# Layer 0's three projections as three fp32r passes of high and low parts instead of plain fp32

## The chip, the cores and the metric

The kernel runs on one core of a Trainium2 chip. The metric is the time of one execution on the device in microseconds (us); a kernel's time is the median of its runs. One more execution was recorded by the hardware profiler, and all views of the trace come from that one.

## The reference

Two graph layers on `x` (8 batches, 2048 nodes, 128 features) with one sparse symmetric adjacency `adj` (2048 x 2048). Layer 0 normalises and rectifies, takes Chebyshev hops with `adj` (both hop matrices are `adj`), and multiplies the five stacked results with `Theta1`:

```python
h = jnp.maximum(_layernorm(x), 0.0)
xs = [h] + _cheb_hops(h, adj, 2) + _cheb_hops(h, adj, 2)
x = x + relu(stack(xs) @ Theta1 + bias)
```

A hop is `x1 = einsum('bnf,nw->bwf', h, adj)`, the second is `2 * hop(x1) - h`. Layer 1 normalises again and is an attention layer: `h @ w`, two scores per node, a leaky rectifier, a softmax over the neighbours that `adj` has, and the weighted sum, added to `x`.

## The kernel before

Layer 0 is turned round: since the feature product and the node product commute, `h` of a node tile is first projected with three 128 x 128 matrices (`t_cat`, lines 1094 to 1101: Z2 for the second hop, Z1 for the first, Z0 for none), and the hops are then done on the projections as `Z0 + adj (Z1 + adj Z2)`. The large products with `adj` (14 of them, by a scheme that saves products) take their inputs apart into a high part of type fp32r and a low part that is the difference, and form hi*hi + hi*lo + lo*hi: three fp32r passes over 512 columns (lines 1243 to 1245). The projections themselves are plain fp32.

**The order of the work** is written out by hand in slots `s`, and each engine runs through the same slots in order. One slot of a product is one `chunk(s)`: 12 passes of 512 columns on TensorE (PE). During slots -2 to 29 each slot also takes one job `j = s + 2` of 32: a node tile of four batches. Per slot PE does, in this order, `chunk(s)`, `transposes(j+1)` (four 128 x 128 transposes of the next job's `h` into PSUM bank 4, line 1171), and `project_a(j)` (12 products of 128 x 128 with 128 columns, line 1184, into banks 5, 6 and 7). The load of a pass's stationary operand into PE, LDWEIGHTS, is an instruction of its own in the trace, on the row PEld.

What the other engines do in a slot, in their order:

- ScalarE (ACT): `high(s+3)` makes the fp32r part of a later chunk of `adj` (line 678), `copy_ht(j)` copies the transposed tile from PSUM to `ht` (line 708), `keep_z2` and `stage_z1` of job j-1 copy Z2 and Z1 out of PSUM (lines 715 and 723), `high_part` makes the fp32r part of a factor (line 741), `normalise` writes `h` (line 699).
- VectorE (DVE): sums of products, `norms` (lines 937, 939), `low(s+3)` makes the low part of the chunk (line 863), `stage_z0(j-1)` takes Z0 out of PSUM with the bias (line 949), `low_part` (line 870), `stats_a(j+4)` (lines 921, 925). In slot -3 it makes `t_cat` (lines 1096 to 1101, counted by the semaphore `set_up`) and then `low(0)`.
- GpSimd (POOL) makes masks and sums and issues the stores of Z1 and Z0 to `z_scratch` (lines 595, 597); SyncE (SP) issues the loads.

**Waits of a job.** `transposes(j)` waits for `h`, and for `copy_ht(j-1)`, since there is one transposed tile in PSUM. `project_a(j)` waits for `copy_ht(j)` and for Z2, Z1 and Z0 of job j-1 to have left PSUM. In slot -2 PE first waits for `set_up` 5. Layer 1 then has one group of 256 products per batch (line 1262, 129 columns, plain fp32, two passes each).

Of the kernel before, what the change touches and what calls it, by code (L numbers as in the profile page):

```python
# [175 lines left out]
def layers(nc, wide, x, adj, theta, bias, gw, a_src, a_dst, z_dram, s_dram, mt_dram, x1_dram, g_dram, ds_dram, pad_dram, out):  # L176

    ctx = ExitStack()
    with ctx:  # L179
        def sb(name, shape, dt=F32):  # L180
            return ctx.enter_context(nc.sbuf_tensor(name, shape, dt))
# [17 lines left out]
        xt = sb("xt", [P, 4, HB, D])  # L199
        h = sb("h", [P, 2, W])  # L200
        ht = sb("ht", [P, 2, W])
        zin = sb("zin", [P, 2, W])
        z_st = sb("z_st", [P, 2, 2, W])
        g1 = sb("g1", [P, NT, GE])
        with nc.sbuf_tensor("mask", [P, Q, KQ * P], BF16) as mask, nc.sbuf_tensor("mask_t", [P, Q, KQ * P], BF16) as mask_t:
# [23 lines left out]
        PS_T, PS_Z2, PS_Z1, PS_Z0 = 4, 5, 6, 7  # L229
        PS_TC, PS_G = 5, (6, 7)  # L230
        second = xt[:, :, :, :].rearrange("p s b f -> p s (b f)")
        s_b = [s_b0[:, :], a_raw[:, 0:Q, :].rearrange("p q c -> p (q c)")]
# [25 lines left out]
        transposed = sem("transposed")  # L258
        ht_ready = sem("ht_ready")
        projected = sem("projected")  # L260
        z2_ready = sem("z2_ready")
# [406 lines left out]
        def _(act):  # L668
# [34 lines left out]
            def copy_ht(j, bank):  # L703

                act.wait_ge(transposed, j + 1)
                if j >= 2:
                    act.wait_ge(projected, j - 1)
                nc.scalar.activation(ht[:, j % 2, :], ps[:, bank, :], ACT.Copy).then_inc(ht_ready, 1)

            def keep_z2(j):  # L710

                half, t = job_place(j)
                tile = home(0, ("Z11", "Z21", "Z12", "Z22")[2 * half + t // TILES])[:, t % TILES, :]
                act.wait_ge(projected, j + 1)
                nc.scalar.activation(tile, ps[:, PS_Z2, :], ACT.Copy).then_inc(z2_ready, 1)

            def stage_z1(j):

                e = j % 2
                act.wait_ge(projected, j + 1)  # L720
                if j >= 2:
                    act.wait_ge(z_out[0][e], j // 2 * DMA)
                nc.scalar.activation(z_st[:, e, 0, :], ps[:, PS_Z1, :], ACT.Copy).then_inc(z1_staged, 1)

# [133 lines left out]
        def _(dve):  # L858
            def low(c):

                q = c % Q
                dve.wait_ge(hi_ready, c + 1)
                nc.vector.tensor_tensor(a_lo[:, q].rearrange("p k c -> p (k c)"), a_raw[:, c % RAW_RING, :],  # L863
                                        a_hi[:, q].rearrange("p k c -> p (k c)").bitcast(F32),
                                        ALU.subtract).then_inc(split_ready, 1)

            def low_part(n, k):
# [199 lines left out]
            for s in range(-7, LAST + NT):  # L1067
# [10 lines left out]
                if 0 <= s < LAST - 3:  # L1078
                    low(s + 3)
                for j in range(JOBS):  # L1080
                    if project_slot(j) == s - 1:
                        stage_z0(j)
# [11 lines left out]
                if s == -3:  # L1094
# [5 lines left out]
                    dve.wait_ge(set_up, 4)  # L1100
                    nc.vector.tensor_scalar(t_cat[:, 0, :], t_cat[:, 0, :], 2.0, None, ALU.mult).then_inc(set_up, 1)
                if s < 0 <= s + 3:
                    low(s + 3)
# [54 lines left out]
        def _(pe):  # L1158
            def transposes(j, bank):
# [6 lines left out]
                if j > 0:  # L1166
                    pe.wait_ge(ht_ready, j)
                if bank == PS_G[0]:
                    pe.wait_ge(g_staged, j - JOBS)
# [4 lines left out]
            def project_a(j):  # L1174

                pe.wait_ge(ht_ready, j + 1)
                if j > 0:
                    pe.wait_ge(z2_ready, j)
                    pe.wait_ge(z1_staged, j)
                    pe.wait_ge(z0_staged, j)  # L1180
                for b in range(HB):
                    h_t = ht[:, j % 2, D * b:D * (b + 1)]
                    for m, bank in enumerate((PS_Z2, PS_Z1, PS_Z0)):
                        last = nc.tensor.matmul(ps[:, bank, D * b:D * (b + 1)], h_t, t_cat[:, m, :], start=True, stop=True)  # L1184
                last.then_inc(projected, 1)
# [23 lines left out]
            def open_bank(n, m):  # L1209
# [6 lines left out]
                if before is None:  # L1216
                    if n == 2 and m == 0:
                        pe.wait_ge(set_up, 6)
                    elif n == 2 and m == 1:
                        pe.wait_ge(set_up, 7)  # L1220
                    elif n == 2 and m == 2:
# [48 lines left out]
            for s in range(-3, LAST + NT):  # L1270
                if s == -2:
                    pe.wait_ge(set_up, 5)
                if 0 <= s < LAST:
# [26 lines left out]
                if s == 29:  # L1300
                    pe.wait_ge(w_in, 3 * DMA)
                    pe.wait_ge(ht_ready, JOBS)
                    nc.tensor.transpose(ps[:, PS_T, 0:D], w_ext[:, 0:D], ident[:, :]).then_inc(w_done, 1)
                if s == 30:
                    pe.wait_ge(set_up, 6)
                    pe.wait_ge(z2_ready, JOBS)
                    nc.tensor.matmul(ps[:, PS_Z2, 0:2], w_t, a_cols, start=True, stop=True).then_inc(w_done, 1)
                if s == 208:
# [202 lines left out]
```

## Time and profile before

| | |
|---|---|
| runs | 1243.95 us (median of 3; 1243.86 to 1244.23) |
| the profiled execution | 1244.19 us |
| its span, first to last instruction | 1242.5 us |
| around the span | 1.7 us |
| PE busy | 1220.0 us, 98% |
| PEld busy | 1106.7 us, 89% |
| DVE, ACT, POOL busy | 909.6, 466.1, 382.1 us |

The span is what the views divide. A row of an instruction group gives line, engine, operation, output and inputs with shapes, the count, then busy time and the mean length of one instruction; after the bar stands the idle time of the engine just before them, and what ended it. A busy PE is not a full PE: a matmul's recorded length includes what lies in the pipeline, and neighbours overlap. For PE the distance between the starts of neighbouring instructions is what counts, and loads (PEld) have starts that follow each other in step with the matmuls. The chain that ended last holds nothing but the last half microsecond of the program here and is not used.

### The profile page before, as it was taken

The numbers are of one execution on the slowest core, as the hardware profiler recorded it, in microseconds if no ns is written. First come the engines' busy times: TensorE is split into PE (matmuls) and PEld (weight loads), VectorE is DVE, ScalarE is ACT, GpSimd is POOL, SyncE is SP. The second block draws the span as 40 slices with busy tenths as digits, with TensorE's granted clock in tenths as the row PEclk, the third lists the DMA queues.
The fourth block names the chain that finished last, engine by engine and source line by source line (L and its number), as shares of the span: only waits on it lengthen the run. The fifth ranks groups of instructions, "written<-read, shape, count | busy, mean of one in ns | idle before, by whom it ended". The sixth has DMA issues, their size and how long they took to land. (4 is left out here: it accounts for less than half of the span.)

```text
span 1242.5 us, 21893 instructions
## 1 busy us (share of the span) xinstructions
PE 1220.0 (98%) x8072; PEld 1106.7 (89%) x8072; DVE 909.6 (73%) x1506; ACT 466.1 (38%) x1031; POOL 382.1 (31%) x379
## 2 busy tenths in 40 slices
PE   5999999999999999999999999999999999999997
PEld 4999898888888888888888889999999999999997
DVE  5655567986767666966788979967778777787773
ACT  6777673333332343663345774330101010101201
POOL 4444465656554651325124344110000000000000
PEclk9999999999999999999999999999999999999999
DMA  8999997989988764749768898313123130404011
GB/s 214 250 227 220 224 282 262 314 286 183 272 292 279 249 190 153 230 158 261 191 212 283 300 317 318 118 58 126 60 77 102 34 127 9 136 0 136 0 35 34
DMA packets 216772, 224.28 MB, mean 181 GB/s; under 512 B 79792, under 2 KB 148304, under 8 KB 215664
## 3 DMA queue, kind: packets, MB, share of 16 engines
q1 hardware_dynamic: 204416, 182.04, 51.8%
q0 software_dynamic: 12272, 41.18, 9.3%
q8 instruction: 45, 0.74, 0.3%
q14 instruction: 39, 0.32, 0.1%
HBM read 147.39 MB, written 67.39 MB: 173 GB/s over the span
## 5 line engine op out<-in xcount | busy, mean ns | idle before, releaser
L1262 PE MATMUL ps<-g,wt 128*128 128x129 f32 (+1 forms) x4096 | 463.9, 276 | 0.0
L1262 PEld LDWEIGHTS ps<-g,wt 128*128 128x128 f32 x4096 | 461.2, 192 | 1.6 <-issue 0.2
L1243 PE MATMUL ps<-parts,a_hi 128*128 128x512 f32 x896 | 356.7, 398 | 0.2 <-DVE blocks L915 0.2
L1245 PE MATMUL ps<-parts,a_lo 128*128 128x512 f32 x896 | 349.6, 390 | 0.0
L1244 PE MATMUL ps<-parts,a_hi 128*128 128x512 f32 x896 | 348.6, 389 | 0.0
L863 DVE TENSOR_TENSOR a_lo<-a_raw,a_hi 128x512 fp32r<-128x512 f32 x224 | 195.7, 875 | 123.3 <-ACT a_hi L678 122.4
L678 ACT ACTIVATE a_hi<-a_raw 128x512 fp32r<-128x512 f32 x224 | 140.9, 630 | 283.7 <-PE ps L1245 283.1
L1245 PEld LDWEIGHTS ps<-parts,a_lo 128*128 128x128 f32 x896 | 168.1, 188 | 36.0
L1243 PEld LDWEIGHTS ps<-parts,a_hi 128*128 128x128 f32 x896 | 168.4, 188 | 32.8 <-DVE blocks L915 1.0
L1244 PEld LDWEIGHTS ps<-parts,a_hi 128*128 128x128 f32 x896 | 168.5, 188 | 32.6
L1012 DVE SCALAR_TENSOR_TENSOR wt<-a_raw,rq,mt 128x2048 f32<-128x2048 f32 x64 | 149.4, 2349 | 44.1 <-PE ps L1262 44.1
L1012 DVE SCALAR_TENSOR_TENSOR wt<-s_b,rq,mt 128x2048 f32<-128x2048 f32 x64 | 149.3, 2346 | 29.8 <-PE ps L1262 29.7
L588 POOL TENSOR_TENSOR blocks<-blocks,zin 128x512 f32<-128x512 f32 x64 | 91.3, 1428 | 112.8 <-DMA zin<-z_scratch 33.8
L870 DVE TENSOR_TENSOR parts<-blocks,parts 128x512 fp32r<-128x512 f32 x112 | 95.9, 857 | 40.8 <-ACT parts L741 40.8
L578 POOL TENSOR_TENSOR a_raw<-a_raw,xt 128x512 f32<-128x512 f32 x64 | 94.0, 1469 | 67.3 <-DMA xt<-sum_scratch 37.3
L699 ACT ACTIVATE h<-xt,nmr,rstd 128x128 f32<-128x128 f32 x256 | 105.3, 486 | 20.7 <-DVE nmr L939 20.2
L843 ACT ACTIVATE scaled<-ps,rden 128x128 f32<-128x128 f32 x128 | 34.0, 417 | 183.0 <-DVE rden L1034 183.0
L629 POOL DMA_DIRECT2D out<-x_t x7 | 8.2, 1178 | 285.6 <-DVE x_t L1044 238.1
L1184 PE MATMUL ps<-t_cat,ht 128*128 128x128 f32 x768 | 92.1, 277 | 2.2 <-DVE z_st L949 2.2
L1184 PEld LDWEIGHTS ps<-t_cat,ht 128*128 128x128 f32 x768 | 89.5, 194 | 2.4 <-issue 2.4
L571 POOL TENSOR_SCALAR mask<-a_raw 128x512 bf16<-128x512 f32 x48 | 76.2, 1589 | 42.2 <-DMA a_raw<-in_adj 42.0
L741 ACT ACTIVATE parts<-blocks 128x512 fp32r<-128x512 f32 x112 | 69.5, 620 | 0.0
(93 smaller groups left out, 775.9 us busy)
## 6 DMA issues: line engine op xcount, KB each, us to landing
a_raw<-in_adj SPq DMA_DIRECT2D x160, 256.0 KB, 4.0
xt<-in_x SPq DMA_DIRECT2D x64, 256.0 KB, 4.1
z_scratch<-z_st POOLq DMA_DIRECT2D x64, 256.0 KB, 3.5
zin<-z_scratch SPq DMA_DIRECT2D x64, 256.0 KB, 3.9
sum_scratch<-a_raw SPq DMA_DIRECT2D x64, 256.0 KB, 4.3
a_raw<-sum_scratch SPq DMA_DIRECT2D x64, 256.0 KB, 4.2
xt<-in_adj SPq DMA_DIRECT2D x48, 256.0 KB, 4.8
g<-g_scratch SPq DMA_DIRECT2D x8, 1040.0 KB, 7.6
```

The source lines that it names most:

```text
L578: nc.gpsimd.tensor_tensor(a_raw[:, c % RAW_RING, :], a_raw[:, c % RAW_RING, :], second[:, q, :], ALU.add if n == 5 else ALU.subtract).then ...
L588: nc.gpsimd.tensor_tensor(tile, tile, zin[:, s, :], ALU.add).then_inc(closed, 1)
L678: nc.scalar.activation(a_hi[:, q].rearrange("p k c -> p (k c)"), a_raw[:, c % RAW_RING, :], ACT.Copy).then_inc(hi_ready, 1)
L699: done = nc.scalar.activation(h[:, j % 2, D * b:D * (b + 1)], xt[:, s, b, :], ACT.Relu, bias=nmr[:, s, b:b + 1], scale=rstd[:, s, b:b + 1])
L863: nc.vector.tensor_tensor(a_lo[:, q].rearrange("p k c -> p (k c)"), a_raw[:, c % RAW_RING, :], a_hi[:, q].rearrange("p k c -> p (k c)").bi ...
L870: nc.vector.tensor_tensor(parts[:, k, 1, :], factor_tile(n, k), parts[:, k, 0, :].bitcast(F32), ALU.subtract).then_inc(part_ready, 1)
L1012: nc.vector.scalar_tensor_tensor(wt[:, u, :], s_b[e], rq[:, e, 0, bass.ds(jj * NW + u, 1)], mt[:, jj * NW + u, :], ALU.max, ALU.mult).then ...
L1184: last = nc.tensor.matmul(ps[:, bank, D * b:D * (b + 1)], h_t, t_cat[:, m, :], start=True, stop=True)
L1243: nc.tensor.matmul(acc(n, m), a_hi[:, q, mm, :], hi, start=k == 0, stop=False)
L1244: nc.tensor.matmul(acc(n, m), a_hi[:, q, mm, :], lo, start=False, stop=False)
L1245: last = nc.tensor.matmul(acc(n, m), a_lo[:, q, mm, :], hi, start=False, stop=k == TILES - 1)
L1262: last = nc.tensor.matmul(ps[:, t // PER, col:col + GC], wt[:, u, P * t:P * (t + 1)], g[e][:, jj * NW + u, 0:GC], start=opens, stop=True, ...
```

## The change

The projection's operands are split as those of the large products are: `t_cat` into `t_hi` and `t_lo` once (two more VectorE instructions over 384 columns), each transposed tile into `h_hi` (ScalarE, in place of `ht`) and `h_lo` (VectorE, a new instruction per job, reading PSUM). Per batch, 3 fp32 products of 128 columns become three fp32r passes over 256 columns (Z2 and Z1 side by side) and three over 128 columns (Z0). Z2 and Z1 lie interleaved in banks 5 and 6, so that the two copies read a strided view. The new tiles take space that later tiles (`ht`, `g1`) use. Waits: `transposes(j)` and `project_a(j)` wait for `h_lo` too, and the set-up counts are two higher.

```diff
+            def low_h(j):
+                dve.wait_ge(ht_ready, j + 1)
+                if j >= 2:
+                    dve.wait_ge(projected, j - 1)
+                nc.vector.tensor_tensor(h_lo[:, j % 2, :], ps[:, PS_T, :], h_hi[:, j % 2, :].bitcast(F32),
+                                        ALU.subtract).then_inc(ht_lo_ready, 1)
...
                 if 0 <= s < LAST - 3:
                     low(s + 3)
+                for j in range(JOBS):
+                    if project_slot(j) == s:
+                        low_h(j)
                 for j in range(JOBS):
                     if project_slot(j) == s - 1:
                         stage_z0(j)
...
                     dve.wait_ge(set_up, 4)
                     nc.vector.tensor_scalar(t_cat[:, 0, :], t_cat[:, 0, :], 2.0, None, ALU.mult).then_inc(set_up, 1)
+                    dve.wait_ge(set_up, 5)
+                    nc.vector.tensor_copy(t_hi[:, :, :], t_cat[:, :, :]).then_inc(set_up, 1)
+                    dve.wait_ge(set_up, 6)
+                    nc.vector.tensor_tensor(t_lo[:, :, :], t_cat[:, :, :], t_hi[:, :, :].bitcast(F32),
+                                            ALU.subtract).then_inc(set_up, 1)
...
                 if j > 0:
                     pe.wait_ge(ht_ready, j)
+                    pe.wait_ge(ht_lo_ready, min(j, JOBS))
...
+                pe.wait_ge(ht_lo_ready, j + 1)
                 for b in range(HB):
-                    h_t = ht[:, j % 2, D * b:D * (b + 1)]
-                    for m, bank in enumerate((PS_Z2, PS_Z1, PS_Z0)):
-                        last = nc.tensor.matmul(ps[:, bank, D * b:D * (b + 1)], h_t, t_cat[:, m, :], start=True, stop=True)
+                    hi, lo = (t[:, j % 2, D * b:D * (b + 1)] for t in (h_hi, h_lo))
+                    for z, m in ((ps[:, PS_Z2 + b // 2, 2 * D * (b % 2):2 * D * (b % 2 + 1)], slice(0, 2)),
+                                 (ps[:, PS_Z0, D * b:D * (b + 1)], slice(2, 3))):
+                        hi_t, lo_t = (t[:, m, :].rearrange("p t f -> p (t f)") for t in (t_hi, t_lo))
+                        nc.tensor.matmul(z, hi, hi_t, start=True, stop=False)
+                        nc.tensor.matmul(z, hi, lo_t, start=False, stop=False)
+                        last = nc.tensor.matmul(z, lo, hi_t, start=False, stop=True)
                 last.then_inc(projected, 1)
...
                 if s == -2:
-                    pe.wait_ge(set_up, 5)
+                    pe.wait_ge(set_up, 7)
...
                 if s == 29:
                     pe.wait_ge(w_in, 3 * DMA)
                     pe.wait_ge(ht_ready, JOBS)
+                    pe.wait_ge(ht_lo_ready, JOBS)
...
                 if s == 30:
-                    pe.wait_ge(set_up, 6)
+                    pe.wait_ge(set_up, 8)
                     pe.wait_ge(z2_ready, JOBS)
+                    pe.wait_ge(z1_staged, JOBS)
```

## Rows read from the trace of the kernel before

**Rows 1.** The page's busy times, and busy time of each engine in three stretches.

```profile
PE 1220.0 (98%) x8072; PEld 1106.7 (89%) x8072; DVE 909.6 (73%) x1506; ACT 466.1 (38%) x1031; POOL 382.1 (31%) x379
...
0.00:23.00 23.00, 8.88 (x59) 8.31 (x60) 13.24 (x68) 14.26 (x33) 8.28 (x11) 1.00 0.74 192
23.00:199.00 176.00, 176.00 (x1199) 159.34 (x1198) 104.77 (x356) 125.87 (x287) 89.83 (x98) 1.00 0.97 249
```

**Rows 2.** PE's three longest waits: engine, line, waited for, us in total, times, longest.

```profile
PE ps L1171 <- POOL ident L556: 11.2, 1, 11.2
PE ps L1184 <- DVE z_st L949: 2.2, 1, 2.2
PE ps L1171 <- ACT ht L708: 0.8, 1, 0.8
```

**Rows 3.** Instruction group of the projections' matmuls.

```profile
L1184 PE MATMUL ps<-t_cat,ht 128*128 128x128 f32 x768 | 92.1, 277 | 2.2 <-DVE z_st L949 2.2
```

**Rows 4.** Loads of PE in one job of slot 13, in order of time: start, us.

```profile
102.73 2.76 PEld L1184 LDWEIGHTS ps<-t_cat,ht 128*128 128x128 f32 x24
105.41 0.19 PEld L1243 LDWEIGHTS ps<-parts,a_hi 128*128 128x128 f32 x1
```

**Rows 5.** Loads of PE between 512-column passes: the first and the seventh.

```profile
599.96 0.19 PEld L1243 LDWEIGHTS ps<-parts,a_hi 128*128 128x128 f32 x1
...
601.32 0.19 PEld L1243 LDWEIGHTS ps<-parts,a_hi 128*128 128x128 f32 x1
```

**Rows 6.** Loads of PE about two products with only two moving columns.

```profile
201.94 0.30 PEld L1307 LDWEIGHTS ps<-g_st 128*128 128x128 f32 x2 [0.17 <-DVE g_st L1106]
202.16 0.19 PEld L1243 LDWEIGHTS ps<-parts,a_hi 128*128 128x128 f32 x1
202.27 0.19 PEld L1244 LDWEIGHTS ps<-parts,a_hi 128*128 128x128 f32 x1
...
733.54 0.19 PEld L1243 LDWEIGHTS ps<-parts,a_hi 128*128 128x128 f32 x1
733.65 0.19 PEld L1244 LDWEIGHTS ps<-parts,a_hi 128*128 128x128 f32 x1
```

**Rows 7.** Loads of PE in layer 1, whose fp32 passes have 129 columns.

```profile
789.86 2.31 PEld L1262 LDWEIGHTS ps<-g,wt 128*128 128x128 f32 x20
```

**Rows 8.** Instruction groups that price the new VectorE and ScalarE work.

```profile
L904 DVE TENSOR_TENSOR blocks<-ps,blocks 128x512 f32<-128x512 f32 x16 | 9.9, 678 | 0.0
L863 DVE TENSOR_TENSOR a_lo<-a_raw,a_hi 128x512 fp32r<-128x512 f32 x224 | 195.7, 875 | 123.3 <-ACT a_hi L678 122.4
```

**Rows 9.** The start in order of time: start, us, what.

```profile
12.15 0.60 DVE L1101 TENSOR_SCALAR t_cat<-t_cat 128x128 f32<-128x128 f32 x1
12.29 0.68 DVE L863 TENSOR_TENSOR a_lo<-a_raw,a_hi 128x512 fp32r<-128x512 f32 x1
...
13.05 0.72 PEld L1171 LDWEIGHTS ps<-ident,h 128*128 128x128 f32 x4 [1.15 <-DVE t_cat L1101]
13.10 0.36 DVE L939 SCALAR_TENSOR_TENSOR nmr<-mv,rstd 128x4 f32<-128x4 f32 x1
...
13.75 3.92 PEld L1184 LDWEIGHTS ps<-t_cat,ht 128*128 128x128 f32 x24
...
18.40 0.59 ACT L723 ACTIVATE z_st<-ps 128x512 f32<-128x512 f32 x1
...
20.42 2.75 PEld L1184 LDWEIGHTS ps<-t_cat,ht 128*128 128x128 f32 x24 [2.36 <-issue]
```

**Rows 10.** Two slots in order of time: VectorE's low part, PE's next transposes, slot 13 then 26.

```profile
105.27 0.69 DVE L863 TENSOR_TENSOR a_lo<-a_raw,a_hi 128x512 fp32r<-128x512 f32 x1
...
108.30 0.60 PE L1171 MATMUL ps<-ident,h 128*128 128x128 f32 x4
...
177.38 0.68 DVE L863 TENSOR_TENSOR a_lo<-a_raw,a_hi 128x512 fp32r<-128x512 f32 x1
...
178.86 0.60 PE L1171 MATMUL ps<-ident,h 128*128 128x128 f32 x4
```

More of the change, by code:

```diff
@@ L200, in layers @@
         h = sb("h", [P, 2, W])
+        with nc.sbuf_tensor("t_hi", [P, 3, D], F32R) as t_hi, nc.sbuf_tensor("t_lo", [P, 3, D], F32R) as t_lo:
+            pass
         ht = sb("ht", [P, 2, W])
@@ L203, in layers @@
         z_st = sb("z_st", [P, 2, 2, W])
+        with nc.sbuf_tensor("h_hi", [P, 2, W], F32R) as h_hi, nc.sbuf_tensor("h_lo", [P, 2, W], F32R) as h_lo:
+            pass
         g1 = sb("g1", [P, NT, GE])
@@ L230, in layers @@
         PS_TC, PS_G = 5, (6, 7)
+        z21 = ps[:, PS_Z2:PS_Z2 + 2, :].rearrange("p a (b t f) -> p a b t f", b=2, t=2)
         second = xt[:, :, :, :].rearrange("p s b f -> p s (b f)")
@@ L259, in layers @@
         ht_ready = sem("ht_ready")
+        ht_lo_ready = sem("ht_lo_ready")
         projected = sem("projected")
@@ L707, in copy_ht @@
                     act.wait_ge(projected, j - 1)
-                nc.scalar.activation(ht[:, j % 2, :], ps[:, bank, :], ACT.Copy).then_inc(ht_ready, 1)
+                to = h_hi if j < JOBS else ht
+                nc.scalar.activation(to[:, j % 2, :], ps[:, bank, :], ACT.Copy).then_inc(ht_ready, 1)
             def keep_z2(j):
@@ L714, in keep_z2 @@
                 act.wait_ge(projected, j + 1)
-                nc.scalar.activation(tile, ps[:, PS_Z2, :], ACT.Copy).then_inc(z2_ready, 1)
+                nc.scalar.activation(tile.rearrange("p (a b f) -> p a b f", a=2, b=2), z21[:, :, :, 0, :], ACT.Copy).then_inc(z2_ready, 1)
             def stage_z1(j):
@@ L722, in stage_z1 @@
                     act.wait_ge(z_out[0][e], j // 2 * DMA)
-                nc.scalar.activation(z_st[:, e, 0, :], ps[:, PS_Z1, :], ACT.Copy).then_inc(z1_staged, 1)
+                nc.scalar.activation(z_st[:, e, 0, :].rearrange("p (a b f) -> p a b f", a=2, b=2), z21[:, :, :, 1, :], ACT.Copy).then_inc(z1_staged, 1)
             def high_part(n, k):
@@ L1217, in open_bank @@
                     if n == 2 and m == 0:
-                        pe.wait_ge(set_up, 6)
+                        pe.wait_ge(set_up, 8)
                     elif n == 2 and m == 1:
-                        pe.wait_ge(set_up, 7)
+                        pe.wait_ge(set_up, 9)
                     elif n == 2 and m == 2:
@@ L1302, in _ @@
                     pe.wait_ge(ht_ready, JOBS)
+                    pe.wait_ge(ht_lo_ready, JOBS)
                     nc.tensor.transpose(ps[:, PS_T, 0:D], w_ext[:, 0:D], ident[:, :]).then_inc(w_done, 1)
                 if s == 30:
-                    pe.wait_ge(set_up, 6)
+                    pe.wait_ge(set_up, 8)
                     pe.wait_ge(z2_ready, JOBS)
+                    pe.wait_ge(z1_staged, JOBS)
                     nc.tensor.matmul(ps[:, PS_Z2, 0:2], w_t, a_cols, start=True, stop=True).then_inc(w_done, 1)
```

## The prediction, made before the changed kernel was run

> **What bounds the kernel now.** I read the page's busy times first, then the busy times by stretch, PE's waits, the group of the projections, and then single loads in order of time, since with a full PE the question is what one pass costs. The reader should see that PE is never without an instruction from 23 to 199 us, the stretch of the projections, while DVE, ACT and POOL are busy for 60, 72 and 51% of it [rows 1]. PE waits only at the start, 11.2 us for the identity, 2.2 us for Z0 of the first job, 0.8 us for the first transposed tile [rows 2]. So whatever is added to or taken from PE's sequence, and every delay of its start, reaches the end in full; work on another engine counts only where it comes too late for PE.
>
> **What one pass costs.** Line 1184 has 768 matmuls in the trace for 32 x 12 products: each plain fp32 product is two passes, 24 per job [rows 3]. The 24 loads of a job begin at 102.73 us and the next chunk's load at 105.41 us [rows 4]: 2.68 / 24 = 0.1117 us per pass. The 512-column fp32r passes follow each other at (601.32 - 599.96) / 6 = 0.2267 us [rows 5]. What sets the 0.1117 us? Two rows say that it is the load of the 128 x 128 operand and not the columns. After a product of two columns, which streams next to nothing, two fp32r loads follow each other by 0.11 us, at 202.16 and 202.27 us, and by 0.11 us at 733.54 and 733.65 us [rows 6]. And passes of 129 columns come at (2.31 - 0.19) / 19 = 0.1116 us, no slower than 128 [rows 7]. An fp32r load is thus as long as an fp32 load, and a short pass cannot be shorter than the load of the one behind it.
>
> **The change, part by part.**
>
> *PE, the number of passes.* Removed: per batch 3 products of two passes, 6 loads. Added: 3 passes of 256 and 3 of 128 columns, 6 loads. A job has 24 passes before and after. The columns are fewer, but they were not the price.
>
> *PE, the 128-column passes (12 a job).* No row has an fp32r pass this short. Load-bound they cost 0.1117 us, with 0.110 us as the lower end (the three loads from 201.94 to 202.27 us [rows 6]): a saving of at most 12 x 32 x 0.0017 = 0.6 us. I take 0.1117 us, no change. The far ends, 0.057 us (a quarter of the 512-column pass) and 0.223 us (two passes), are the rivals below.
>
> *PE, the 256-column passes (12 a job).* Again no row. At the 2.4 GHz level 0.2267 us are 544 cycles for 512 columns, one a cycle and 32 over. If the 32 belong to the pass, 256 columns take 288 cycles or 0.120 us; if they grow with the columns, 0.1133 us; the load alone gives 0.1117 us. In the short passes nothing grows with a column [rows 7], so I take the fixed extra, 0.120 us: 12 x 32 x (0.120 - 0.1117) = +3.2 us. With the other ends it is +0.6 or 0.
>
> The Trainium skill (TensorE: Matmul & The Clock Gate, Back-to-back issue gap) gives about 81 ns as the sustained spacing of load and matmul pairs at 128 columns; no run here shows it, and the fp32 passes are at 112 ns. With that figure for the 128-column passes, my estimate of the sum would fall by 384 x 0.031 = 11.8 us, and the change would be a gain.
>
> *VectorE, h_lo.* 32 new instructions of 128 x 512 from PSUM and SBUF. Nearest rows: 0.678 us for a difference from PSUM, 0.875 us on average for an fp32r low part, delays by POOL included [rows 8]. I take 0.69 us: 22 us in all, on an engine with 71 us idle in the stretch [rows 1]. On DVE, Z0 of the job before, the factors' low part, and the statistics stand behind it; PE waits for the first two. `transposes(j+1)` waits for it. In an ordinary slot `low` ends at 105.96 us, `h_lo` would end at 106.65 us, and PE comes to the transposes at 108.30 us [rows 10]: 1.6 us to spare. The tightest of the slots 0 to 28 is 26, where `low` ends at 178.06 us, `h_lo` at 178.75 us, and PE comes at 178.86 us; Z0 behind it then ends some 0.1 us after PE wants it. Price 0.1 us; 0 to 1 us if three or four slots turn tight. Without that cover it would be 32 x 0.7 = 22 us.
>
> *ScalarE.* `h_hi` in place of `ht`, and Z2 and Z1 read with a stride: same number and size, taken at 0, since ACT has 50 us idle in the stretch [rows 1] and hands PE nothing late there [rows 2]. A copy takes 0.59 us [rows 9]; were the three a tenth longer and ACT the bound, that would be 32 x 0.18 = 6 us.
>
> *The added waits of PE* are met early after the start, as the slots above show; the last, in slot 30, asks for Z1 of the last job: the projections end with the stretch at 199 us, a Z1 copy is done 1.3 us after (below), and PE loads the product behind that wait at 201.94 us [rows 6]. No DMA is added or moved; the stores of Z1 and Z0 wait for the same copies.
>
> *The start.* `t_hi` and `t_lo` (384 columns each) wait in turn for the full end of line 1101, 12.75 us [rows 9], and stand ahead of `low(0)`, `norms(2)` and `h_lo(0)` on DVE. Bounds for the two together: 0.3 us (line 1101 let the next instruction start after 0.14 us [rows 9]) and 1.75 us (two of 0.875 us [rows 8]); I take 1.0 us, nearest to three quarters of a 0.68 us low part each. Then `low(0)` runs from 13.8 to 14.5 us, `norms(2)` ends at 15.0 us (0.49 us behind it as before, 12.97 and 13.46 us [rows 9]), `h_lo(0)` at 15.7 us. The second transposes wait for that: 15.75 instead of 13.05 us [rows 9], 2.7 us late. The first projections end 2.7 us late too, their loads at 20.4 us in place of 17.7 us. Z1 of job 0 was staged 1.3 us after that, at 18.99 us [rows 9]; so 21.7 us, and `project_a(1)`, which began at 20.42 us, begins then: +1.3 us. The remaining 1.4 us are covered by 2.36 us in which PE waited for Z0 anyway [rows 9]. Ends: 0.3 us with short instructions, +2.0 us with long ones. The first 24 loads took 3.92 us and the second 2.75 us [rows 9], so PE starts at a lower pace, although the granted clock over 0 to 23 us reads 1.00 [rows 1]; the longer gap ahead of them can add that 1.2 us once more: +3.2 us at most.
>
> *Sum:* 0 + 3.2 + 0.1 + 1.3 = +4.6 us on the profiled execution's 1244.19 us (span 1242.5 and 1.7 around it), which stood 0.24 us above the median of the runs: 1248.5 us. A measurement of this kernel can tell about 0.2%, 2.5 us, from no change; the forecast is +0.37%, not far beyond it.
>
> **The rivals.**
>
> *A. Short fp32r passes cost double.* The program may run a 128-column fp32r product as it runs an fp32 one, in two passes or at their price, so that the change does for Z0 not what it says. For it: 0.223 us is what a 128-column product costs in line 1184 now. Against it: 512 columns of fp32r cost no more than that, 0.2267 us. Price: 12 x 32 x 0.1117 = +42.9 us, 1291 us. It decides from the first job, on the group of the projections.
>
> *B. Passes go by their columns.* If the loads hid behind the passes, 4608 columns a job at 0.2267 / 512 us would take 2.04 us in place of 2.68 us: -0.64 x 32 = -20.5 us, with the start 1224.8 us. With the figure of the Trainium skill's section it would be in between, about 1234 us by my estimate. It decides where a load under 0.1 us is seen. Against it: the loads 0.11 us apart in [rows 6], with nothing to hide behind.
>
> *C. No difference.* The 256-column passes cost the load, or 0.1133 us, the short ones save up to 0.6 us, and the start loses 0.3 to 1.3 us: -0.3 to +2.0 us, 1243.6 to 1246 us. Against it only the 32 extra cycles. It has the mechanism of the forecast; one term is smaller.
>
> *D. VectorE becomes the late one.* `h_lo` waits for ACT's copy, and DVE loses its lead. For it: slot 26. Against it: 40% idle. Each slot that is late by 0.3 us in all 32 would give +10 us, 1258 us.
>
> **How the numbers follow.** The forecast (loads bind, the wide passes cost a little more, the start loses a little) gets 0.53, C 0.27, A 0.10, B 0.07, D 0.03. Faster by more than 0.2% is B alone: 0.07. Within 0.2% is C: 0.27. Slower are the forecast, A and D: 0.66. The range runs from 1243.6 us (C at its lower end) to 1251.4 us (3.2 us for the start, 3.2 us for the wide passes, 1 us for tight slots); outside are A, B and D, 0.20.
>
> **What would show it.** Right: in the new trace still 24 loads a job, 0.112 us apart behind 128-column passes and 0.113 to 0.120 us behind 256-column ones, a job of some 2.7 to 2.8 us, the second job's loads beginning near 21.7 us where they began at 20.42 us, DVE near 72% in the stretch. Wrong: loads about 0.07 us apart (B), 36 passes a job or a gap of 0.22 us at Z0's (A), PE waiting for `h_lo` in many slots (D), or a second job that does not move.

## The result, and the profile after

The changed kernel takes 1248.33 us, the median of 10 runs (1246.54 to 1252.58), beside 1243.84 us for the kernel before on the same chip (10 runs, 1243.50 to 1244.34): a ratio of 1.0041, with a 95% interval of 1.0032 to 1.0049. It is slower by 4.5 us. The forecast was 1248.5 us. The profiled execution took 1251.98 us (span 1250.3), one of the three longest of the ten, so its start shows more of a loss than the median has; this matters below.

First the busy times of the page and the stretch from 23 to 199 us (columns as in [rows 1]):

```profile
PE 1227.2 (98%) x8072; PEld 1113.6 (89%) x8072; DVE 930.3 (74%) x1540; ACT 466.2 (37%) x1031; POOL 380.0 (30%) x379
...
23.00:199.00 176.00, 176.00 (x1163) 159.72 (x1164) 120.01 (x390) 126.32 (x290) 84.33 (x95) 1.00 0.89 233
```

PE has as many matmuls as before (8072) and is still never idle in the stretch. DVE went from 60% to 68% of it (120.01 of 176 us); the prediction said near 72%. The 29 `h_lo` in it take 19.8 us; the rest of DVE's work in the stretch is 4.6 us less than before, 2.3 us of it in the low parts of the chunks (30 of 688 ns instead of 31 of 737).

PE's three longest waits (columns as in [rows 2]):

```profile
PE ps L1195 <- POOL ident L562: 10.7, 1, 10.7
PE ps L1195 <- DVE h_lo L879: 3.6, 1, 3.6
PE ps L1211 <- ACT z_st L730: 0.5, 1, 0.5
```

The new one is 3.6 us, once, for the low part of the first tile. The 2.2 us for Z0 of the first job are gone; PE comes later there and waits only 0.5 us, for ACT's copy of Z1. No other wait for `h_lo` is long enough to stand here.

The groups that the change made, by form (columns as in [rows 3]):

```profile
L1213 PE MATMUL ps<-t_hi,h_lo 128*128 128x128 f32 x128 | 36.1, 282 | 0.0
...
L879 DVE TENSOR_TENSOR h_lo<-ps,h_hi 128x512 fp32r<-128x512 f32 x32 | 21.8, 682 | 1.9 <-ACT h_hi L715 1.9
```

There is one matmul record for each of the 32 x 4 products on a line: a 128-column fp32r product is one pass, not two. `h_lo` costs 0.682 us (0.69 us was taken). Durations of overlapping matmuls are not their price; the spacing of the loads is, as in [rows 4]. One job at full pace, PE's loads in order of time:

```profile
32.26 0.19 PEld L1211 LDWEIGHTS ps<-t_hi,h_hi 128*128 128x128 f32 x1
32.37 0.19 PEld L1212 LDWEIGHTS ps<-t_lo,h_hi 128*128 128x128 f32 x1
32.49 0.19 PEld L1213 LDWEIGHTS ps<-t_hi,h_lo 128*128 128x128 f32 x1
32.61 0.19 PEld L1211 LDWEIGHTS ps<-t_hi,h_hi 128*128 128x128 f32 x1
32.73 0.19 PEld L1212 LDWEIGHTS ps<-t_lo,h_hi 128*128 128x128 f32 x1
32.83 0.19 PEld L1213 LDWEIGHTS ps<-t_hi,h_lo 128*128 128x128 f32 x1
32.95 0.19 PEld L1211 LDWEIGHTS ps<-t_hi,h_hi 128*128 128x128 f32 x1
33.06 0.19 PEld L1212 LDWEIGHTS ps<-t_lo,h_hi 128*128 128x128 f32 x1
...
35.01 0.19 PEld L1272 LDWEIGHTS ps<-parts,a_hi 128*128 128x128 f32 x1
```

In this trace the load for a pass begins with the pass ahead of it, or up to 0.05 us behind that pass's start (loads of line 1213 at 45.04 and 45.39 us, matmuls of line 1212 at 45.04 and 45.34 us), so a spacing shows the price of an earlier pass. The pattern repeats every six loads: three spacings of some 0.12 us, three of some 0.11 us. Over jobs 2 to 29 the means are 0.1185 us and 0.1102 us for passes of 256 and of 128 columns. The job above takes 35.01 - 32.26 = 2.75 us, the mean of these jobs is 2.744 us, and before it was 2.68 us [rows 4]. That is +0.065 us a job, some 2 us over 32 jobs.

The start, VectorE first, then PE's loads (to be set beside [rows 9]):

```profile
12.29 0.69 DVE L1121 CAST t_hi<-t_cat 128x384 fp32r<-128x384 f32 x1
13.01 0.56 DVE L1123 TENSOR_TENSOR t_lo<-t_cat,t_hi 128x384 fp32r<-128x384 f32 x1
13.49 0.68 DVE L870 TENSOR_TENSOR a_lo<-a_raw,a_hi 128x512 fp32r<-128x512 f32 x1
...
14.58 0.68 DVE L879 TENSOR_TENSOR h_lo<-ps,h_hi 128x512 fp32r<-128x512 f32 x1
```

```profile
15.37 0.71 PEld L1195 LDWEIGHTS ps<-ident,h 128*128 128x128 f32 x4 [3.97 <-issue]
16.07 0.34 PEld L1211 LDWEIGHTS ps<-t_hi,h_hi 128*128 128x128 f32 x1
...
22.80 0.29 PEld L1211 LDWEIGHTS ps<-t_hi,h_hi 128*128 128x128 f32 x1 [0.83 <-issue]
...
27.88 0.33 PEld L1272 LDWEIGHTS ps<-parts,a_hi 128*128 128x128 f32 x1
28.09 0.33 PEld L1273 LDWEIGHTS ps<-parts,a_hi 128*128 128x128 f32 x1
28.52 0.33 PEld L1274 LDWEIGHTS ps<-parts,a_lo 128*128 128x128 f32 x1
...
30.55 0.19 PEld L1273 LDWEIGHTS ps<-parts,a_hi 128*128 128x128 f32 x1
30.77 0.19 PEld L1274 LDWEIGHTS ps<-parts,a_lo 128*128 128x128 f32 x1
```

The chain on DVE is the one that was written down: `t_hi`, `t_lo`, `low(0)`, the statistics, `h_lo(0)`, with its end at 15.26 us (15.7 was predicted) and the second transposes at 15.37 us instead of 13.05 [rows 9]. From the end of `t_cat` (line 1101 before, 1119 now) to the end of `h_lo(0)` it takes 3.01 us, where 15.7 - 12.75 = 2.95 us was predicted; `t_cat` itself ended 0.5 us sooner in this execution. But job 1's loads begin at 22.80 us, not at 21.7, and the first chunk's at 27.88 us where they began at 23.10 in the kernel before. The reader should look at the second column. Loads that start on the faster pace are listed with 0.19 us, here they have 0.33 us, and the 512-column passes of the chunk stand (28.52 - 28.09) = 0.43 us apart, later 0.22 us. Of PE's two levels (1.2 and 2.4 GHz), this is the lower one in all of job 0, in all of job 1 and in more than half of the first chunk; the faster pace comes at 30.4 us. I call the two *half pace* and *full pace*, and read them from the spacing, as the granted clock of the stretch reads 1.00. In the kernel before, full pace came at about 16.2 us, within the fp32 passes of job 0.

So the loss has two parts, one per slot and one at the start; a section behind the experiments puts them together from several executions.

### The profile page after: what moved, and what is told of

Read it like the earlier page. It is cut to its first block and busy times, and to the rows that moved or that the text cites. A ratio compares the mean times of both kernels' runs of the same rounds, so it can differ in the third digit from the quotient of the medians.

```text
span 1250.3 us, 21971 instructions
## 1 busy us (share of the span) xinstructions
PE 1227.2 (98%) x8072; PEld 1113.6 (89%) x8072; DVE 930.3 (74%) x1540; ACT 466.2 (37%) x1031; POOL 380.0 (30%) x379
## 5 line engine op out<-in xcount | busy, mean ns | idle before, releaser
L870 DVE TENSOR_TENSOR a_lo<-a_raw,a_hi 128x512 fp32r<-128x512 f32 x224 | 190.8, 854 | 123.1 <-ACT a_hi L684 122.1
L1027 DVE SCALAR_TENSOR_TENSOR wt<-s_b,rq,mt 128x2048 f32<-128x2048 f32 x64 | 149.3, 2346 | 29.8 <-PE ps L1291 29.7
L885 DVE TENSOR_TENSOR parts<-blocks,parts 128x512 fp32r<-128x512 f32 x112 | 104.7, 934 | 37.6 <-ACT parts L748 37.6
L705 ACT ACTIVATE h<-xt,nmr,rstd 128x128 f32<-128x128 f32 x256 | 105.2, 486 | 22.1 <-DVE nmr L954 21.7
L1211 PE MATMUL ps<-t_hi,h_hi 128*128 128x256 f32 (+1 forms) x256 | 74.0, 289 | 0.5 <-ACT z_st L730 0.5
L1212 PE MATMUL ps<-t_lo,h_hi 128*128 128x256 f32 (+1 forms) x256 | 73.1, 286 | 0.0
L1213 PE MATMUL ps<-t_hi,h_lo 128*128 128x256 f32 (+1 forms) x256 | 72.9, 285 | 0.0
```

The lines of the kernel that those rows point to most:

```text
L705: done = nc.scalar.activation(h[:, j % 2, D * b:D * (b + 1)], xt[:, s, b, :], ACT.Relu, bias=nmr[:, s, b:b + 1], scale=rstd[:, s, b:b + 1])
L885: nc.vector.tensor_tensor(parts[:, k, 1, :], factor_tile(n, k), parts[:, k, 0, :].bitcast(F32), ALU.subtract).then_inc(part_ready, 1)
L1027: nc.vector.scalar_tensor_tensor(wt[:, u, :], s_b[e], rq[:, e, 0, bass.ds(jj * NW + u, 1)], mt[:, jj * NW + u, :], ALU.max, ALU.mult).then ...
L1211: nc.tensor.matmul(z, hi, hi_t, start=True, stop=False)
```

## The experiments

The theory was the prediction's: loads set the price of a short pass, a 256-column pass costs a little more, and the start loses by the chain through `h_lo(0)`. The rivals were that short fp32r passes go by their columns, and that the extra wait for DVE costs something in each slot. A third question came with the trace: what the half pace at the start costs, and whether it is in every execution.

**The changed kernel once more.** No edit.

> The changed kernel once more, one look, to see the start of another execution. If the loss is 1.9 us of longer slots plus a start that depends on when PE comes to its full pace, the slots are again 5.93 us, and whatever differs from the first look's 1251.98 us lies ahead of the first full-pace pass (it was at 30.2 us there; a run of 1247 us should show it some 4 us of lost time earlier). If the spread of 6 us comes from the slots or from later stages, the start is the same and the slots differ.

It took 1247.09 us. The slot is the same (5.93 us), the start is not; the first loads of job 1 and of the first chunk:

```profile
21.40 0.19 PEld L1211 LDWEIGHTS ps<-t_hi,h_hi 128*128 128x128 f32 x1 [0.36 <-issue]
...
24.14 0.19 PEld L1272 LDWEIGHTS ps<-parts,a_hi 128*128 128x128 f32 x1
```

Full pace came at 18.7 us, within job 0, and the first chunk's loads at 24.14 us, 3.74 us sooner than in the first profiled execution; its time is 4.89 us shorter. The time at which full pace comes differs from execution to execution of one program.

**fp32 passes with the low-part chain kept.** All added work and waits stay, `h_lo` too, but the passes are the plain fp32 ones again, from `h_hi` kept in full fp32. What is left of the change is its start and its load on DVE and ACT.

```diff
-        with nc.sbuf_tensor("h_hi", [P, 2, W], F32R) as h_hi, nc.sbuf_tensor("h_lo", [P, 2, W], F32R) as h_lo:
+        with nc.sbuf_tensor("h_hi", [P, 2, W], F32) as h_hi, nc.sbuf_tensor("h_lo", [P, 2, W], F32R) as h_lo:
...
-                        nc.tensor.matmul(z, hi, hi_t, start=True, stop=False)
-                        nc.tensor.matmul(z, hi, lo_t, start=False, stop=False)
-                        last = nc.tensor.matmul(z, lo, hi_t, start=False, stop=True)
+                    for z, m in ((ps[:, PS_Z2 + b // 2, 2 * D * (b % 2):2 * D * (b % 2) + D], 0),
+                                 (ps[:, PS_Z2 + b // 2, 2 * D * (b % 2) + D:2 * D * (b % 2 + 1)], 1),
+                                 (ps[:, PS_Z0, D * b:D * (b + 1)], 2)):
+                        last = nc.tensor.matmul(z, hi, t_cat[:, m, :], start=True, stop=True)
```

> Every new wait and every new VectorE instruction of the change is kept, but the passes are the plain fp32 ones of before (h_lo comes out as zero and is not used). Theory 1 (the h_lo chain delays the start, and short fp32r passes hold the pace down): slots back at 5.88 us, PE's full pace reached within the first job, the second job's loads begin near 21.7 us, 1245 to 1246 us. Theory 2 (it is the gap in PE's work ahead of the first job that holds the pace down, whatever the passes are): the pace rises as late as in the changed kernel, near 30 us in some runs, 1246 to 1250 us with a spread of several us. If VectorE's extra work is what costs, 1248 us or more with slots of 5.93 us.

Measured: 1245.83 us (10 runs, 1244.92 to 1247.07) beside 1244.28, ratio 1.0011 (1.0002 to 1.0021). PE's loads at the start, and its transposes three slots apart later:

```profile
14.80 0.72 PEld L1195 LDWEIGHTS ps<-ident,h 128*128 128x128 f32 x4 [4.04 <-issue]
15.50 4.76 PEld L1211 LDWEIGHTS ps<-t_cat,h_hi 128*128 128x128 f32 x24
...
21.75 2.75 PEld L1211 LDWEIGHTS ps<-t_cat,h_hi 128*128 128x128 f32 x24 [0.96 <-issue]
...
62.34 0.58 PEld L1195 LDWEIGHTS ps<-ident,h 128*128 128x128 f32 x4
...
79.97 0.59 PEld L1195 LDWEIGHTS ps<-ident,h 128*128 128x128 f32 x4
```

Job 1 begins at 21.75 us, where the prediction had put it (21.7), but that is luck. `t_cat` ended at 11.80 us in this execution, 0.95 us sooner than before, and with a chain of 2.9 us the second transposes came at 14.80 us instead of the predicted 15.75. Job 0 then took 4.76 us for its loads instead of 3.92, as full pace came only at 19.7 us, which the sum had not in it. The two offset each other. The run costs 1245.83 - 1244.28 = 1.55 us. In the traces (1245.82 and 1244.19 us) 1.3 us of the difference stand ahead of the first chunk (24.43 us instead of 23.10), and 0.3 us arise near 180 us, where two slots, by the transposes, take 6.04 and 6.02 us: it is the tight place of [rows 10]. The others take (79.97 - 62.34) / 3 = 5.88 us, as before. So the 32 low parts on DVE and the waits for them cost nothing in an ordinary slot: rival D falls, and the added time per slot belongs to the passes.

**All passes over 128 columns.** The 256-column passes are cut in two; 36 loads a job in place of 24, for the same columns.

```diff
-                    for z, m in ((ps[:, PS_Z2 + b // 2, 2 * D * (b % 2):2 * D * (b % 2 + 1)], slice(0, 2)),
+                    for z, m in ((ps[:, PS_Z2 + b // 2, 2 * D * (b % 2):2 * D * (b % 2) + D], slice(0, 1)),
+                                 (ps[:, PS_Z2 + b // 2, 2 * D * (b % 2) + D:2 * D * (b % 2 + 1)], slice(1, 2)),
```

> The three fp32r passes over 256 columns become six over 128: the same columns, 36 loads a job in place of 24. Theory 1 (a short pass costs its load, 0.1105 us): a job takes 3.98 us, slots are 1.23 us longer, +37 to +41 us, 1285 to 1289 us. Rival (passes go by their columns): no change, 1246 to 1252 us.

Measured: 1297.01 us (4 runs, 1296.58 to 1297.70), ratio 1.0420 (1.0403 to 1.0438). Nine passes in a slot at full pace, then PE's transposes three slots apart:

```profile
68.17 0.19 PEld L1212 LDWEIGHTS ps<-t_hi,h_hi 128*128 128x128 f32 x1
...
69.17 0.19 PEld L1212 LDWEIGHTS ps<-t_hi,h_hi 128*128 128x128 f32 x1
```

```profile
60.38 0.59 PEld L1195 LDWEIGHTS ps<-ident,h 128*128 128x128 f32 x4
...
82.08 0.58 PEld L1195 LDWEIGHTS ps<-ident,h 128*128 128x128 f32 x4
```

A pass costs (69.17 - 68.17) / 9 = 0.111 us, and the slot (82.08 - 60.38) / 3 = 7.233 us, 1.30 us longer than after the change (5.935): 12 more passes at 0.108 us each. (Among themselves, 128-column fp32r passes thus cost what fp32 passes cost, 0.1117 us; the 0.1102 us of the changed kernel stand in a row with wide passes.) With the columns unchanged, a price by columns would have added nothing. The slots give 32 x 1.30 = 41.6 us; the run lost 48.7 us against 1248.33, 8 us above the upper end of what was expected. About 7 us lie outside the steady slots, and the start shows a place for them: job 0, job 1 and the whole first chunk ran at half pace, up to 38.8 us, with 36 passes a job at 0.213 us.

**Z0's passes over 64 columns.** Half of Z0 stays zero; the kernel is there for its time alone.

```diff
+            nc.vector.memset(ps[:, PS_Z0, :], 0.0)
...
+                        if m.start == 2:
+                            z, hi_t, lo_t = z[:, 0:D // 2], hi_t[:, 0:D // 2], lo_t[:, 0:D // 2]
```

> The 128-column passes of Z0 are cut to 64 columns (half of Z0 is left at zero), loads unchanged. Theory 1 (the load is the price): slots unchanged at 5.93 us, 1246 to 1252 us. Rival (columns are the price): 12 passes a job shorter by 64 x 0.44 ns, 0.34 us a job, -10.9 us, near 1237 us.

Measured: 1252.30 us (4 runs, 1252.01 to 1253.46), ratio 1.0065 (1.0048 to 1.0082). PE's transposes three slots apart:

```profile
61.23 0.58 PEld L1196 LDWEIGHTS ps<-ident,h 128*128 128x128 f32 x4
...
79.06 0.59 PEld L1196 LDWEIGHTS ps<-ident,h 128*128 128x128 f32 x4
```

The slot is (79.06 - 61.23) / 3 = 5.943 us; half the columns of 12 passes a job are gone, and no time with them. At 64 columns a pass has the price that it has at 128: 0.1102 us, again in a row with wide passes. The time is still 4 us over the median of the changed kernel, and just outside the upper end that was expected, since full pace came only at 31.0 us, behind job 0, job 1 and ten passes of the first chunk. Its four runs lie beside or above the three longest of the changed kernel; why all four are so long is not shown, since one alone has a trace.

**Two jobs in plain fp32, then the change.** If half pace and the chain through `h_lo(0)` are what the start costs, then jobs 0 and 1 as before, and the split of the matrices behind them, should give it back.

```diff
+FIRST = 2
...
+                if j < FIRST:
+                    for b in range(HB):
+                        h_t = h_full[:, j % 2, D * b:D * (b + 1)]
...
+                            last = nc.tensor.matmul(z, h_t, t_cat[:, m, :], start=True, stop=True)
+                    last.then_inc(projected, 1)
+                    return
```

> Jobs 0 and 1 in plain fp32 without h_lo, the split of the matrices moved behind them; jobs 2 to 31 as in the changed kernel. Theory 1 (the start and the longer passes are separate losses): PE starts as in the kernel before, first full-pace pass near 16 us, slots of 5.93 us; 30 jobs x 0.055 us = +1.7 us, 1245.5 us against 1243.8 before, spread of the runs about 1 us. Rival (all of the loss is in the slots, or the start's loss is not the h_lo chain): 1248 us with the spread of 6 us.

Measured: 1247.13 us (11 runs, 1245.81 to 1247.82) beside 1244.04, ratio 1.0020 (1.0011 to 1.0029), 1.6 us over what was expected. Full pace came at 15.6 us and job 1's loads at 20.64 us, close to before's 20.42. The gain was lost two jobs later. VectorE's move of Z0 there, in this kernel and then in the kernel before:

```profile
33.22 0.69 DVE L967 TENSOR_TENSOR z_st<-ps,bias_b 128x512 f32<-128x512 f32 x1 [3.62 <-DMA z_scratch<-z_st]
```

```profile
31.18 0.69 DVE L949 TENSOR_TENSOR z_st<-ps,bias_b 128x512 f32<-128x512 f32 x1 [3.21 <-DMA z_scratch<-z_st]
```

In both, DVE waits for the store of an earlier job's Z0 to leave the staging buffer. Before, the wait ends at 31.18 us, ahead of PE's next transposes (31.62 us), and costs PE nothing. Here it ends at 33.22 us; the move is done at 33.91 us, PE's job 3, which needs the bank, begins at 34.14 us after 1.46 us without work, and the slot takes 7.42 us in place of 5.93. (The trace puts PE's idle time down to ACT's `h_hi`, which ended last, at 34.03 us; but that tile is the next job's, and job 3 does not wait for it.) The 1.49 us of this slot are most of the 2.3 us by which this execution (1247.82 us) lies above the expected 1245.5. The eleven runs form two groups, five of 1245.8 to 1246.3 us and six of 1247.1 to 1247.8 us. Whether the lower five lack this wait is not shown: the profiled run is one of the upper six. The steady slot is 5.93 us, as after the change.

**Z0 alone in plain fp32.** The price list says what to do: a 128-column product takes three loads as fp32r and two as plain fp32, whereas a 256-column product takes three instead of four. So Z2 and Z1 stay split over 256 columns, Z0 goes back to fp32: 20 loads a job. ACT copies the tile in full and then rounds it to `h_hi`; DVE takes `h_lo` from that copy. Two things change with it: `t_hi` and `t_lo` hold two matrices in place of three, and the transposes no longer wait for `h_lo`, as it does not read PSUM any more.

```diff
-                to = h_hi if j < JOBS else ht
-                nc.scalar.activation(to[:, j % 2, :], ps[:, bank, :], ACT.Copy).then_inc(ht_ready, 1)
+                nc.scalar.activation(ht[:, j % 2, :], ps[:, bank, :], ACT.Copy).then_inc(ht_ready, 1)
...
+                nc.scalar.activation(h_hi[:, j % 2, :], ht[:, j % 2, :], ACT.Copy).then_inc(ht_hi_ready, 1)
...
+                    nc.tensor.matmul(z, hi, hi_t, start=True, stop=False)
+                    nc.tensor.matmul(z, hi, lo_t, start=False, stop=False)
+                    nc.tensor.matmul(z, lo, hi_t, start=False, stop=True)
+                    last = nc.tensor.matmul(ps[:, PS_Z0, D * b:D * (b + 1)], ht[:, j % 2, D * b:D * (b + 1)], t_cat[:, 2, :], start=True, stop=True)
```

> Z0 goes back to plain fp32 (8 passes a job), Z2 and Z1 stay fp32r over 256 columns (12 passes): 20 loads a job. ScalarE makes ht and from it h_hi, VectorE takes h_lo from ht. Theory 1 (price by loads): 12 x 0.1187 + 8 x 0.1117 = 2.32 us a job against 2.68 before, -0.36 x 32 = -11.6 us, and a start that is 1 to 4 us late: 1233 to 1237 us. Rival (columns are the price, 0.223 us for a plain fp32 product): no gain on the changed kernel, 1248 us or more; if ScalarE's extra copy is late, PE waits for h_lo in the slots and the time is above 1240 us.

Measured: 1235.29 us (4 runs, 1234.22 to 1235.53) beside 1244.04, ratio 0.9927 (0.9912 to 0.9943). It beats both kernels. One batch and the next one's first load, then PE's transposes three slots apart:

```profile
64.79 0.19 PEld L1215 LDWEIGHTS ps<-t_hi,h_hi 128*128 128x128 f32 x1
64.90 0.19 PEld L1216 LDWEIGHTS ps<-t_lo,h_hi 128*128 128x128 f32 x1
65.02 0.19 PEld L1217 LDWEIGHTS ps<-t_hi,h_lo 128*128 128x128 f32 x1
65.14 0.31 PEld L1218 LDWEIGHTS ps<-t_cat,ht 128*128 128x128 f32 x2
65.36 0.19 PEld L1215 LDWEIGHTS ps<-t_hi,h_hi 128*128 128x128 f32 x1
```

```profile
64.23 0.59 PEld L1200 LDWEIGHTS ps<-ident,h 128*128 128x128 f32 x4
...
80.74 0.58 PEld L1200 LDWEIGHTS ps<-ident,h 128*128 128x128 f32 x4
```

Five loads in 0.57 us, and a slot of (80.74 - 64.23) / 3 = 5.50 us, 0.38 us less than before. Over 32 jobs that would be 12 us; 8.75 us arrived. In the trace a few slots are longer (5.82 us the first, 5.87 us one near 122 us, 6.51 us one near 170 us), with PE waiting once for each of three things: 0.9 us for ACT's move of Z1 (job 1), 0.8 us for Z0 (at 170.8 us), 0.7 us for `h_lo` (job 0). DVE and ACT have less slack now that the slot is shorter (132.5 and 149.3 of the 176 us from 23 to 199 us).

**The same with two plain fp32 jobs at the start.** The edit is that of the fifth experiment on top of this one.

> As the kernel with Z0 in plain fp32 and 20 loads a job, and with jobs 0 and 1 all in plain fp32 so that the start is that of the kernel before. Theory 1: 30 x -0.36 = -10.9 us, 1233 us, with a spread of about 1 us, faster than both kernels. Rival: as for the run without the old start.

Measured: 1234.96 us (4 runs, 1234.69 to 1235.28), ratio 0.9923 (0.9908 to 0.9939), two microseconds over what was expected and not to be told from the kernel without it. Where it lost them the trace shows in part, on DVE and PE:

```profile
169.15 1.77 DVE L889 TENSOR_TENSOR h_lo<-ht,h_hi 128x512 fp32r<-128x512 f32 x1
...
171.75 0.19 PEld L1231 LDWEIGHTS ps<-t_hi,h_hi 128*128 128x128 f32 x1 [1.80 <-issue]
```

One `h_lo` took 1.77 us instead of 0.68, Z0 behind it is late, PE stands for 1.80 us, and the slot is 7.33 us long in place of 5.50. In the kernel without this start the slot at the same place takes 6.51 us, also behind a long `h_lo` (1.78 us). What stretches it was not tried, but the traces have a hint. In both kernels `h_lo` reads two tiles in SBUF, and each `h_lo` of more than 0.9 us (three without this start, four with it) had POOL computing beside it for over two thirds of its time; others of 0.69 us had it beside them, too. In the kernels in which `h_lo` reads PSUM, none took more than 0.70 us, not even those with POOL computing all along.

**PE kept busy at the start.** Eight products of the identity with itself, in the gap in which PE waits for `h_lo(0)`, their result never read; nothing else is edited.

```diff
+                    for _ in range(8):
+                        nc.tensor.matmul(ps[:, 3, 0:P], ident[:, :], ident[:, :], start=True, stop=True)
                     pe.wait_ge(set_up, 7)
```

> The changed kernel, with eight plain fp32 products of the identity put into an unused bank where PE waits for h_lo of job 0 (16 passes, some 3.4 us at half pace); nothing else differs. Theory 1 (part of the start's loss is that PE idles there and then has only short fp32r passes to come to full pace with): full pace is reached before or early in job 0, the second job's loads begin at 20.8 to 21.4 us, no run is near 1250 us, median 1246 to 1247 us, 1 to 2 us under the changed kernel on the same chip. Rival (the pace plays no part; the loss is the late h_lo and the slots alone): the same median and spread as the changed kernel, 1248 us with runs up to 1252 us.

Measured: 1247.64 us, the median of 6 runs (1246.19, 1246.61, 1247.47, 1247.82, and twice 1252.96) beside 1244.08, ratio 1.0044 (1.0027 to 1.0061). The profiled execution is the one of 1246.19 us:

```profile
11.07 3.35 PEld L1302 LDWEIGHTS ps<-ident 128*128 128x128 f32 x16
15.77 0.19 PEld L1211 LDWEIGHTS ps<-t_hi,h_hi 128*128 128x128 f32 x1
...
20.52 0.19 PEld L1211 LDWEIGHTS ps<-t_hi,h_hi 128*128 128x128 f32 x1 [0.29 <-issue]
...
23.27 0.19 PEld L1272 LDWEIGHTS ps<-parts,a_hi 128*128 128x128 f32 x1
```

There the fill did what it was for: full pace at 14.2 us, job 0 at full pace from its first pass, job 1's loads at 20.52 us, the first chunk's at 23.27 us, within 0.17 us of before. What remained is 1246.19 - 1244.19 = 2.00 us, nearly all of it the price of the slots. But two of the six runs took 1252.96 us, where the expectation had none near 1250. They have no trace, so where they lost their time is open. As a remedy the fill did not work: the median is 0.7 us under that of the unfilled kernel on the same chip (next experiment), less than the spread of either, and that spread is the one that the rival had foretold.

**The changed kernel beside it, in five runs.** No edit.

> The changed kernel again, on the same chip as the run with the filled gap, for its spread. Theory 1: 1246.5 to 1252.6 us as in its first ten runs, and where the profiled execution is a short one, full pace within job 0 and the second job near 21.4 us; where it is a long one, full pace only behind the 512-column passes of the first chunk. Rival: the spread does not go with the pace.

Measured: 1248.37 us (1248.37, 1251.98, 1248.35, 1248.67, 1247.51), ratio 1.0040 (1.0027 to 1.0053): the result again, its spread too.

```profile
25.45 0.19 PEld L1272 LDWEIGHTS ps<-parts,a_hi 128*128 128x128 f32 x1
```

Full pace came at 20.4 us, close to the end of job 0, and the first chunk at 25.45 us: a third start of one and the same program.

## The two parts put together

Four profiled executions hold the changed passes with different starts. Beside the profiled execution of before (first chunk's load at 23.10 us, time 1244.19 us):

| execution | full pace at | first chunk's load, against before | time, against before | difference of the two |
|---|---|---|---|---|
| with the fill | 14.2 us | +0.17 us | +2.00 us | 1.83 us |
| changed, once more | 18.7 us | +1.04 us | +2.90 us | 1.86 us |
| changed, beside the fill | 20.4 us | +2.35 us | +4.18 us | 1.83 us |
| changed, first | 30.4 us | +4.78 us | +7.79 us | 3.01 us |

Three of four have the same remainder, 1.83 to 1.86 us. That is what the slots cost, as the first loads of job 2 and of job 31 show, in the kernel before and then, for job 31, in the changed one:

```profile
26.30 2.76 PEld L1184 LDWEIGHTS ps<-t_cat,ht 128*128 128x128 f32 x24
...
196.26 2.87 PEld L1184 LDWEIGHTS ps<-t_cat,ht 128*128 128x128 f32 x24
```

```profile
204.03 0.19 PEld L1211 LDWEIGHTS ps<-t_hi,h_hi 128*128 128x128 f32 x1
```

The changed kernel takes 204.03 - 32.26 = 171.77 us, before it was 196.26 - 26.30 = 169.96 us, 1.81 us apart. Of these, 0.25 us are two slots that wait for VectorE (below), and 1.56 us are the passes. The fourth execution has 1.2 us more, since its first chunk itself ran at half pace for the most part. So after the change the price is about 1.8 us for the slots in every profiled execution, plus a start that varies, 1.0 to 6.0 us in the three of the changed kernel (0.2 us with the fill). On the medians, 4.5 us: 1.8 for the slots and, by subtraction, 2.7 for the start.

What the start costs cannot be split into a price of the chain and one of the pace. With the fill the whole chain is there (`h_lo(0)` ends at 15.26 us, as in the first execution), job 0 runs at full pace, and the first chunk comes only 0.17 us late. With the plain fp32 passes the chain is there too, job 0 is at half pace for most of its loads, and the first chunk comes 1.33 us late. The delay of the chain is thus mostly covered by waits that were there before, and how much of it shows depends on how long job 0 takes. These are single executions, and `t_cat`, with which the chain begins, ended anywhere from 11.80 to 12.90 us in them, 12.75 us before.

## Why the prediction was right, by its steps

*The number of passes and their price.* Right. 24 loads a job, and the load sets the price of a short pass: 0.110 to 0.112 us at 128 columns, the same slot at 64 columns within 0.01 us, and +0.108 us for each added pass with no added column. Rival A fell with the first job at full pace (one record a pass, 0.11 us), rival B with it: no two loads of a job lie less than 0.1 us apart, and twelve more passes on the same columns cost 41.6 us. By the figure that the prediction drew from the Trainium skill (TensorE: Matmul & The Clock Gate, Back-to-back issue gap, about 81 ns at 128 columns) the change would have been a gain; no run here shows that figure, the measured 110 to 112 ns decide. (The two estimates that the prediction made by that figure do not agree: 11.8 us off its sum is 1236.7 us, and the 1234 us under rival B leave out its own 3.2 us.)

*The size of that term.* The prediction had +3.2 us. It took 0.120 us for 256 columns and 0.1117 us for 128. Measured are 0.1185 and 0.1102 us, each a little less: 384 x 0.0068 - 384 x 0.0015 = +2.0 us by the spacings, 1.6 us in the slots from job 2 to job 31. The saving on the short passes, which the prediction named as a lower end (0.110 us), is there in this mix of passes; among themselves, in the third experiment, they cost 0.111 to 0.112 us.

*VectorE.* Right. `h_lo` takes 0.682 us. The tight place of [rows 10] (transposes at 178.86 us before) is the one that got longer: the slot that ends there, with transposes now at 186.20 us, takes 6.01 us and the next one 6.09 us instead of 5.93, some 0.25 us in all, where 0.1 us was the price and 1 us the end. With the passes undone the same two slots lose 0.3 us, and the ordinary slot pays nothing: 5.88 us.

*ScalarE and the last waits at the end of the stretch.* Nothing that can be told from zero: ACT hands PE one thing late, once, ahead of job 1, 0.5 us, in the place of the 2.2 us for which PE waited there for VectorE [rows 2].

*The start.* This is the step that was off, and it made up for the other. The chain was right: 2.9 to 3.0 us from the end of `t_cat` to that of `h_lo(0)` in every profiled execution that has it whole, for 2.95 us. What failed is what the lower pace was given, nothing in the sum and "that 1.2 us once more: +3.2 us at most" in the range. That supposed that job 0 of the new passes leaves the lower pace as early as job 0 of the old ones, which took 3.92 us for 24 loads [rows 9]. In the changed kernel job 0 was at half pace for all or most of its passes in every profiled execution, and in the longest of them job 1 and most of the first chunk too, +6.0 us instead of at most +3.2. On the median the start was +2.7 us, for +1.3. So the two errors, -1.5 us on the slots (1.8 for 3.2 + 0.1) and +1.4 us on the start, roughly cancelled, and the forecast is within 0.2 us of the median by luck in part. Of the sixteen timed executions of the changed kernel three (1251.98 twice and 1252.58) lie above the range's upper end of 1251.4 us.

*Rival C.* It asked for a start of at most 1.3 us and 256-column passes at the load's price. The passes, at 1.6 to 2.0 us, lie between its -0.6 to +0.6 us and the forecast's 3.2 us; its start did not come, and the medians of 1248.33 and 1248.37 us lie beyond its 1246.

*Rival D.* It fell with the ordinary slot of 5.88 us in the second experiment and with the list of PE's waits.

## What to carry to other kernels

Where the moving operand has 128 columns or less, count the loads of the stationary operand and not the columns: three fp32r passes cost three loads where one plain fp32 product costs two. They were cheaper here where two products could be joined to 256 columns (three loads for four). Sorted product by product that is a gain of 8.75 us here, where the change in one piece lost 4.5. And a change that delays an engine's first work is to be followed through the first jobs on a trace of its own: what was just covered there (a store that frees a buffer, a lower pace) decides in place of what was removed.

## What the runs showed of the hardware that was not expected

- fp32r passes over 64 and over 128 columns have one price, 0.110 us each beside wide passes, and 0.1116 us for 128 columns among themselves; 256 columns cost 0.1185 us, only 7 to 8 ns more.
- Full pace (2.4 GHz level) came late, and at different times, behind the short fp32r passes: at 18.7, 20.4 and 30.4 us in three executions of one program, at 31.0 us with Z0 over 64 columns, at 38.8 us with all passes over 128, at 15.6 to 19.7 us in the kernels in which job 0 ran in plain fp32. The 19.7 us are of the one fp32 kernel in which PE waits for `h_lo(0)` ahead of job 0, and they lie among the times of the changed kernel; so whether the kind of pass or the gap ahead of it makes full pace late is not shown. (In its ten runs the time spread over 2.15 us.) In the latest of all, at 38.8 us, PE had issued its passes without a gap from 26.0 to 38.5 us at the lower level. The granted clock of the profile read 1.00 all the while (15 to 30 us in the first execution after the change, 26 to 38.5 us with all passes over 128); the spacing of the passes (0.213 us, then 0.11 us) shows it.
- The time of one program spread over 6.04 us in ten runs after, over 0.84 us before. In the profiled executions the slots were the same and the start made the difference; for the others that is not shown.
- The same difference on VectorE took 0.68 us, and never more than 0.70 us, when it read PSUM, and up to 1.78 us when both its inputs lay in SBUF and POOL was at work beside it. That POOL is the cause is not shown.
